# Expert rows weighted as they leave PSUM and added in DRAM into two accumulators

### Which function is being tuned?

```python
scores = sigmoid(einsum('ed,btd->bte', gate_w, x)) + gate_b
weights, indices = top_k(scores, 4)
weights = weights / weights.sum(-1, keepdims=True)
shared_out = silu(x @ w1_shared) * (x @ w3_shared) @ w2_shared      # 256 -> 176 -> 256
router_probs = (weights[..., None] * one_hot(indices, 16)).sum(-2)
h3 = silu(einsum('btd,edc->btec', x, w1_routed) * einsum('btd,edc->btec', x, w3_routed))
experts_out = einsum('btec,ecd->bted', h3, w2_routed)
return shared_out + einsum('bted,bte->btd', experts_out, router_probs)
```

### What was edited?

The combine weights of a token (16 floats) are stored behind its feature row in DRAM, so a gathered row is 272 floats. A one-hot vector of each block's expert picks the weight of every row by one summed product on VectorE, and the copy out of PSUM becomes a multiplication by that weight. The scatter is an adding one. Blocks of even number add into one accumulator of 1,024 rows and blocks of odd number into another; both are filled with zeros by one DMA beforehand. Before scatter i GpSimd waits until scatter i-2 has landed, and before a gather it waits also for the weight sum of the block that had the buffer. The tail reads two rows a token, in eight DMAs of two tiles and one accumulator each, and adds them in 16 plain operations. The nine operations that built the weights by slot are gone; two that build the one-hot vectors are new.

```diff
@@ -57,8 +57,9 @@
     out_v = out.rearrange("(t a) c d -> (a c) t d", a=BT)
 
 
-    feat = nc.dram_tensor("feature_rows", [NT, D], F32)
-    yrows = nc.dram_tensor("expert_rows", [NBT * P + TOPK1 * NT, D], F32)
+    feat = nc.dram_tensor("feature_rows", [NT, D + E1], F32)
+    PADS = -(-(NBT * P + NT) // NT) * NT
+    yrows = nc.dram_tensor("expert_sums", [PADS + 2 * NT, D], F32)
 
     top = ExitStack()
     with top:
...
@@ -164,7 +165,7 @@
         sparse = ExitStack()
         rows = sb("rows", [P, T, D], F32, sparse)
         ft = sb("ft", [P, T, KD, P], F32, sparse)
-        xg = [sb(f"xg{i}", [P, D], F32, sparse) for i in range(RING)]
+        xg = [sb(f"xg{i}", [P, D + E1], F32, sparse) for i in range(RING)]
         yb = [sb(f"yb{i}", [P, D], F32, sparse) for i in range(RING)]
         xT = [sb(f"xT{i}", [P, KD, P], F32, sparse) for i in range(2)]
         h1 = [sb(f"h1_{i}", [P, HID], F32, sparse) for i in range(2)]
...
@@ -187,12 +188,12 @@
         sparse = ExitStack()
         mov = sb("mov", [P, TK, 2, NBT], BF16, sparse)
         rhot = sb("rhot", [P, TK, P], BF16, sparse)
-        eqw = sb("eqw", [P, T, TOPK1, E1], F32, sparse)
+        ehot = sb("ehot", [P, NBT, E1], F32, sparse)
         sparse.close()
         under_w13 = sb("under_w13", [P, 3 * KD * NT], F32, ph2)
 
         sparse = ExitStack()
-        back1 = sb("back1", [P, T, TOPK1, D], F32, sparse)
+        back1 = sb("back1", [P, T, 2, D], F32, sparse)
         sparse.close()
         w13 = sb("w13", [P, KD, E1, 2 * HID], F32, ph2)
         ws13 = sb("ws13", [P, KD, 2 * HID], F32, ph2)
...
@@ -230,7 +231,8 @@
         ri = sb("ri", [P, TK], I32, ph2)
         bf = sb("bf", [P, TK], BF16, ph2)
         rf = sb("rf", [P, TK], BF16, ph2)
-        wts = sb("wts", [P, TK], F32, ph2)
+        sw = [sb(f"sw{i}", [P, 1], F32, ph2) for i in range(RING)]
+        wjunk = [sb(f"wjunk{i}", [P, E1], F32, ph2) for i in range(RING)]
         bsum = sb("bsum", [P, NBT], F32, ph2)
         hi128 = sb("hi128", [P, NBT], F32, ph2)
         sidx = sb("sidx", [P, NBT], I32, ph2)
...
@@ -457,6 +462,9 @@
                 sp.dma_start(wd_s[:, e], wd[e].rearrange("e i d -> i e d")).then_inc(s, 16)
 
             sp.wait_ge(s_x1, T)
+            sp.wait_ge(s_zero, 4)
+            sp.dma_start(yrows[PADS:, :].rearrange("(a p) d -> p a d", p=P),
+                         x1[:, T, :].unsqueeze(1).broadcast_to([P, 2 * T, D])).then_inc(s_zacc, 16)
             sp.dma_start(sel0[:], c_sel0.bitcast(BF16)).then_inc(s_sel, 16)
             for k in range(KD):
                 r, c = slice(k * P, (k + 1) * P), slice(k * HC, (k + 1) * HC)
...
@@ -469,13 +477,17 @@
 
             for t in range(T):
                 sp.wait_ge(s_rows, t + 1)
-                sp.dma_start(feat[t * P:(t + 1) * P, :], rows[:, t, :]).then_inc(s_feat, 16)
+                sp.dma_start(feat[t * P:(t + 1) * P, 0:D], rows[:, t, :]).then_inc(s_feat, 16)
+            sp.wait_ge(s_cw, 1)
+            sp.dma_start(feat[:, D:].rearrange("(t p) e -> p t e", p=P),
+                         comb[:, 0:T * E1].rearrange("p (t e) -> p t e", e=E1)).then_inc(s_feat, 16)
 
             for j in range(RING):
                 sp.wait_ge(s_put[j], 16 * ((NB + RING - 1 - j) // RING))
-            back_v = yrows[NBT * P:, :].rearrange("(k t p) d -> t p k d", k=TOPK1, t=T)
-            for t in range(T):
-                sp.dma_start(back1[:, t, :, :], back_v[t]).then_inc(s_back[t], 16)
+            back_v = yrows[PADS:, :].rearrange("(k t p) d -> p t k d", k=2, t=T)
+            for t in range(T // 2):
+                for k in range(2):
+                    sp.dma_start(back1[:, 2 * t:2 * t + 2, k, :], back_v[:, 2 * t:2 * t + 2, k, :]).then_inc(s_back[t], 16)
 
             for t in range(T):
                 sp.wait_ge(s_fin, t + 1)
...
@@ -1375,6 +1387,7 @@
 
                 if i >= RING:
                     pool.wait_ge(s_xT, i - RING + 1)
+                    pool.wait_ge(s_sw, i - RING + 1)
                 nc.gpsimd.indirect_dma_start(
                     xg[i % RING][:], None, feat[:, :],
                     bass.IndirectOffsetOnAxis(ap=gidx[:, i:i + 1].bitcast(U32), axis=0),
...
@@ -1383,15 +1396,18 @@
             def block_scatter(i):
 
                 pool.wait_ge(s_y, i + 1)
+                if i >= 2:
+                    pool.wait_ge(s_put[(i - 2) % RING], 16 * ((i - 2) // RING + 1))
                 nc.gpsimd.indirect_dma_start(
                     yrows[:, :], bass.IndirectOffsetOnAxis(ap=sidx[:, i:i + 1].bitcast(U32), axis=0),
-                    yb[i % RING][:], None,
+                    yb[i % RING][:], None, compute_op=ALU.add,
                 ).then_inc(s_put[i % RING], 16)
 
             def experts():
 
                 pool.wait_ge(s_gidx, 1)
-                pool.wait_ge(s_feat, 16 * T)
+                pool.wait_ge(s_feat, 16 * (T + 1))
+                pool.wait_ge(s_zacc, 16)
                 for i in range(RING + 3):
                     block_gather(i)
                 for i in range(NB):
...
@@ -1703,7 +1723,7 @@
                 dve.wait_ge(s_sig[1], 1)
                 choose(E, K, gbias, sig)
                 V.tensor_scalar(maskb[:, 0:T * E], rest[:, 0:T * E], NONE, None, ALU.is_equal).then_inc(s_mask, 1)
-                combine(E, score)
+                combine(E, score, s_cw)
 
                 dve.wait_ge(s_rank, 1)
                 rank = X0[:, 0:(T + 1) * E].rearrange("p (t e) -> p t e", e=E)
...
@@ -1742,16 +1762,16 @@
                 dve.wait_ge(s_slot, 1)
                 dve.wait_ge(s_hi, 1)
                 then(V.tensor_tensor(hi128[:], hi128[:], padrow[:], ALU.max))
-                then(V.tensor_tensor(sidx[:], hi128[:], X1[:, 0:n], ALU.add))
+                def parity(z, o):
+                    return z.rearrange("p (b o) -> p o b", o=2)[:, o, :]
+
+                V.tensor_tensor(parity(sidx[:], 0), parity(hi128[:], 0), parity(X1[:, 0:n], 0), ALU.add)
+                then(V.scalar_tensor_tensor(parity(sidx[:], 1), parity(hi128[:], 1), float(NT), parity(X1[:, 0:n], 1),
+                                            ALU.add, ALU.add))
                 V.tensor_scalar(gidx[:], sidx[:], NT - 1, None, ALU.bitwise_and).then_inc(s_gidx, 1)
-
-                for k in range(K):
-                    last = V.tensor_tensor(eqw[:, :, k, :], mp[:], topp[:, :, k:k + 1].broadcast_to([P, T, E]), ALU.is_equal)
-                then(last)
-                for k in range(K):
-                    last = V.tensor_tensor(eqw[:, :, k, :], eqw[:, :, k, :], per_expert(comb, E), ALU.mult)
-                then(last)
-                then(V.tensor_reduce(wts[:], eqw[:].rearrange("p t k e -> p (t k) e"), AX.X, ALU.add))
+                then(V.tensor_tensor(ehot[:], cst[:].unsqueeze(1).broadcast_to([P, n, E]),
+                                     iotab[:].unsqueeze(2).broadcast_to([P, n, E]), ALU.is_le))
+                then(V.tensor_tensor(ehot[:], ehot[:], bt3[:], ALU.subtract))
 
             def experts():
 
...
@@ -1759,7 +1779,15 @@
                     dve.wait_ge(s_dn, i + 1)
                     if k is not None:
                         dve.wait_ge(s_put[j], k)
-                    V.tensor_copy(yb[j][:], down_bank[j % 2][:, 0:D]).then_inc(s_y, 1)
+                    dve.wait_ge(s_sw, i + 1)
+                    V.tensor_scalar(yb[j][:], down_bank[j % 2][:, 0:D], sw[j][:], None, ALU.mult).then_inc(s_y, 1)
+
+                def block_weights(i, j, k, last_y):
+                    dve.wait_ge(s_xg[j], k)
+                    if last_y is not None:
+                        dve.wait_ge(s_y, last_y)
+                    V.scalar_tensor_tensor(wjunk[j][:], xg[j][:, D:], 1.0, ehot[:, bass.ds(i, 1), :].rearrange("p a e -> p (a e)"),
+                                           ALU.mult, ALU.mult, accum_out=sw[j][:]).then_inc(s_sw, 1)
 
                 def act_copy(i, j):
                     dve.wait_ge(s_aT, i + 1)
...
@@ -1768,6 +1796,9 @@
 
                 def group(i, n=RING, first=False):
                     for j in range(n):
+                        if n == RING or j < n - 1:
+                            block_weights(i + j + 1, (j + 1) % RING, 4 * i + 16 + 16 * (j == RING - 1),
+                                          None if first and j < RING - 1 else i + j - 2)
                         dve.wait_ge(s_h1, i + j + 1)
                         V.tensor_tensor(prod1[j % 2][:], h1[j % 2][:], qbanks[:, 2 + j % 2, HID:2 * HID],
                                         ALU.mult).then_inc(s_prod, 1)
...
@@ -1822,14 +1854,9 @@
                 V.tensor_tensor(x1[:, t, :], x1[:, t, :], xin[:, t, :], ALU.add)
             experts()
             for t in range(T):
-                dve.wait_ge(s_back[t], 16)
-                for k in range(TOPK1):
-                    r = V.scalar_tensor_tensor(x1[:, t, :], back1[:, t, k, :], wts[:, t * TOPK1 + k:t * TOPK1 + k + 1],
-                                               x1[:, t, :], ALU.mult, ALU.add)
-                    if k < TOPK1 - 1:
```

(22 more changed lines are left out.)

### What does the profiler show before the change?

How to read it: one execution, slowest core, us unless ns; L and a number is a source line. 1 busy time by engine, 2 the same in 40 slices (tenths; PEclk the granted TensorE clock), 3 DMA queues, 4 the chain that set the end, 5 groups by cost and what they waited for, 6 DMA issues and landing times.

```text
span 509.5 us, 7591 instructions
## 1 busy us (share of the span) xinstructions
PE 432.4 (85%) x2532; PEld 350.6 (69%) x2547; DVE 267.9 (53%) x632; ACT 193.3 (38%) x486; POOL 202.0 (40%) x221
## 2 busy tenths in 40 slices
PE   1689558999999999977799999998799999999800
PEld 0468547988989898976477777865477777777600
DVE  2787504657565575665433333569544444444447
ACT  3483410544344353325343333253344444444200
POOL 5422161112121112305355554014667777777500
PEclk9988675999999999989899999999899999999955
DMA  6860000000000000801998100110233333333266
GB/s 186 294 166 2 1 10 0 1 1 0 0 0 0 0 0 7 242 1 28 275 237 168 37 0 0 52 33 1 72 94 101 103 101 102 103 103 103 82 217 207
DMA packets 36841, 39.90 MB, mean 78 GB/s; under 512 B 5345, under 2 KB 31889, under 8 KB 36689
## 3 DMA queue, kind: packets, MB, share of 16 engines
q1 hardware_dynamic: 31649, 26.99, 19.4%
q0 software_dynamic: 5024, 12.59, 7.7%
q10 hardware_dynamic: 144, 0.00, 0.0%
HBM read 31.31 MB, written 8.26 MB: 78 GB/s over the span
## 4 chain that ended last, share of the span: by engine, by line
PE 73%; DVE 11%; DMA 5%; issue 4%; ACT 3%; POOL 3%; SPq 0%; DVEq 0%; POOLq 0%; ACTq 0%
PE qbanks L857 11%; PE bank L876 8%; PE bank L490 7%; PE bank L492 7%; PE bank L491 7%; PE bank L529 5%; PE qbanks L490 5%; PE qbanks L492 4%; PE qbanks L491 4%; DVE x L1827 3%; PE bank L520 2%; PE qbanks L847 2%; PE bank L866 2%; PE bank L546 1%; DMA wqkv<-in_L_ffn_wq 1%
## 5 line engine op out<-in xcount | busy, mean ns | idle before, releaser
L857 PE MATMUL qbanks<-w,xT 128*128 x188 | 64.9, 468 | 0.5 <-ACT xT L1188 0.5
L1386 POOL DMA_INDIRECT expert_rows<-yb,sidx x47 | 46.3, 986 | 21.1 <-DVE yb L1762 10.7
L1378 POOL DMA_INDIRECT xg<-feature_rows,gidx x47 | 45.9, 976 | 16.3 <-issue 11.9
L876 PE MATMUL bank<-w_s,aT 88*128 x188 | 49.5, 386 | 1.4 <-DVE aT L1766 1.4
L876 PEld LDWEIGHTS bank<-w_s,aT 88*128 88x128 f32 x188 | 36.0, 192 | 14.2 <-issue 1.9
L1772 DVE TENSOR_TENSOR prod<-h,qbanks 128x176 f32<-128x176 f32 x47 | 15.9, 338 | 54.4 <-ACT h L1196 54.4
L1314 POOL TENSOR_TENSOR qk<-qk,rot 128x512 f32<-128x512 f32 x16 | 20.4, 1275 | 59.4 <-DVE rot L1475 59.4
L857 PEld LDWEIGHTS qbanks<-w,xT 128*128 128x128 f32 x188 | 32.8, 195 | 11.0 <-issue 1.3
L490 PE MATMUL bank<-wo_h,oT_h 128*128 128x256 f32 x128 | 38.5, 301 | 0.7 <-DVE oT_l L1603 0.7
L492 PE MATMUL bank<-wo_h,oT_l 128*128 128x256 f32 x128 | 36.4, 284 | 0.0
L491 PE MATMUL bank<-wo_l,oT_h 128*128 128x256 f32 x128 | 36.3, 284 | 0.0
(11 more groups left out here) (236 smaller groups left out, 1088.6 us busy)
## 6 DMA issues: line engine op xcount, KB each, us to landing
w<-in_L_ffn_w_routed SPq DMA_DIRECT2D x4, 1408.0 KB
back<-expert_rows SPq DMA_DIRECT2D x8, 512.0 KB, 7.3
w_s<-in_L_ffn_w_routed SPq DMA_DIRECT2D x2, 1408.0 KB
wqkv<-in_L_ffn_wq SPq DMA_DIRECT2D x4, 512.0 KB, 6.7
wo_raw<-in_L_ffn_wo SPq DMA_DIRECT2D x4, 512.0 KB, 4.5
wa<-in_L_ffn_qnorm_w SPq DMA_DIRECT2D x1, 1024.0 KB, 9.7
wg_s<-in_L_ffn_wg SPq DMA_DIRECT2D x2, 512.0 KB, 5.5
wu_s<-in_L_ffn_wu SPq DMA_DIRECT2D x2, 512.0 KB, 6.7
```

Source lines behind the costliest of these rows:

```text
L857: last = pe.matmul(qbanks[:, 2 + i % 2, 0:2 * HID], xT[i % 2][:, k, :], w13[:, k, bass.ds(e, 1), :].rearrange("p a n -> p (a n)"), start=k ...
L876: last = pe.matmul(down_bank[i % 2][:, 0:D], aT[i % 2][0:HC, k, :], w2_s[0:HC, k, bass.ds(e, 1), :].rearrange("p a n -> p (a n)"), start=k ...
L1378: nc.gpsimd.indirect_dma_start(xg[i % RING][:], None, feat[:, :], bass.IndirectOffsetOnAxis(ap=gidx[:, i:i + 1].bitcast(U32), axis=0),).th ...
L1386: nc.gpsimd.indirect_dma_start(yrows[:, :], bass.IndirectOffsetOnAxis(ap=sidx[:, i:i + 1].bitcast(U32), axis=0), yb[i % RING][:], None,).t ...
```

### How long did it take before?

| | before |
|---|---|
| median of 3 runs | 508.94 us (508.25 to 512.93) |
| the profiled execution's own time | 511.3 us |
| its span | 509.5 us |
| TensorE busy | 432.4 us (85%) |
| VectorE busy | 267.9 us (53%) |
| ScalarE busy | 193.3 us (38%) |
| GpSimd busy | 202.0 us (40%) |
| share of TensorE in the chain that ended last | 73% |
| share of VectorE in it | 11% |
| share of DMA in it | 5% |

### What was expected?

TensorE was taken to pace the loop at about 2.49 us a block, GpSimd as full, so only the tail gains: 8.8 - 1.5 - 0.2, about 7 us less, 502 us. It predicted 502.5 us, range 498 to 513 us.

### Faster or slower?

New time over old: 1.0435, so slower.

The changed kernel took 531.38 us (median; 530.52 to 534.74) against 509.01 us of the kernel before in the same runs: a ratio of 1.0435, with a 95% interval of 1.0365 to 1.0506. It is slower by 22.4 us. The profiled executions span 530.0 and 509.5 us.

A forecast was written before the change was run, and what follows sets the result against it.

The forecast's parts named there:

- GpSimd is as full: Block loop: 40 scatters and 38 gathers take 76.4 us of 100 us, the 23.8 us between them nearly all issue.
- how much two more waits a block would cost: Block loop, GpSimd: two added waits at perhaps 0.05 us each make 2.57 us a block 2.67, mostly taken up by the rings.
- the price of the scatter on GpSimd: Block loop: a scatter was taken to hold GpSimd about 1.0 us.
- The landing of a scatter: End of the loop: the last scatter, now adding in DRAM, lands 1.5 us later than its 2.4 us, an estimate.
- The wait for the scatter two before: Block loop: two blocks are 5.0 us, so an adding scatter may take some 4.5 us to land before slowing the loop.
- The tail, 8.8 us less: After the last landing: 16 plain adds take about 7.0 us in place of 15.8 us for 32 weighted adds.
- the sums read back land ahead of the adds: Tail: the two sums are half the bytes and should land before VectorE's adds; no separate time given.
- VectorE's new work: Block loop: one small sum a block in VectorE's idle time; rows leave PSUM in one operation, as before.
- The slot indices: Slot index computation: one more small operation, 0.2 us.
- The zeroing and the store of the weights: Ahead of the block loop: both fit into earlier slack, with no time added.
- The strongest way to the other side: Block loop: adding scatter lands in 6 us, 3.1 us a block, 28 us less 7 us, 530 us; slower by over 1%: 0.25.

### Why was the prediction wrong?

The main cause of the measured outcome is GpSimd's own time for an adding scatter. The instruction holds it for 1.59 us instead of 0.99 us, and GpSimd had no time to spare. A gather, a scatter and two gaps of 0.30 us took it 2.57 us a block against TensorE's 2.49 us; the buffers took up the small lag, and after the last gather GpSimd had caught up (1.1 to 2.0 us idle before each of the last four scatters). With the adding scatter a block takes it 3.19 us, and TensorE waits for gathered rows. Put alone into the kernel before, with no new wait, no wider rows and the old tail, it made 510.28 us into 535.56 us; with plain scatters put back into the changed kernel, and nothing else altered, it took 501.95 us (it then overwrites rows where it should add them). The longer time belongs to the instruction and not to a queue that filled up: the first adding scatter, with no other ahead of it, already held GpSimd for 1.62 us. Why the instruction is longer was not tried; its packets of one row, where the plain one has packets of four, fit it.

The steps of the prediction, one by one:

- "GpSimd is as full" as TensorE in the loop: right, and it is why a longer scatter could not hide. But from it came only the question how much two more waits a block would cost, and they cost nothing: the gaps stayed at 0.30 us.
- The step that failed was the price of the scatter on GpSimd: it "holds GpSimd about 1.0 us", carried over from the plain scatter as if adding changed only what happens after the issue. It holds it for 1.59 us. This term was missing from the sum: 0.60 us for each of 47 scatters is 28 us of GpSimd's time (74.4 us busy in place of 46.3), and the stretch from the first gather to the last landing grew by 27.0 us.
- The landing of a scatter, put at 1.5 us more with no row for it: near in size. The median went from 2.4 to 3.8 us, and the last one, which ends the loop, from 2.40 to 3.54 us, 1.1 us more. Both count from the start of the instruction; from its end a median scatter landed after 1.4 us before and after 2.2 us now.
- The wait for the scatter two before was to cost nothing while an adding scatter lands within 4.5 us. In the body of the loop that held, and in the kernel before the wait alone made no difference (510.14 against 510.28 us). The prediction missed that it binds when the gathers have ended and a backlog of scatters is left: two of them then take 4.4 us (3.7 us to land and 0.7 us to see it), against 3.7 us without the wait. The seven last steps took 15.40 us with it and 13.06 us without, so 2.3 us. With plain scatters and this wait in the kernel before, only one scatter of the last eight came late by it, by 0.6 us, and then GpSimd waited for VectorE's rows as before.
- The tail, 8.8 us less: right. From the last landing to the end the span is 8.9 us shorter (21.86 to 12.95 us), and with plain scatters the whole changed kernel gained 8.3 us. That the sums read back land ahead of the adds held but for one wait of 0.42 us.
- VectorE's new work, one small sum a block in its idle time and one operation for the rows out of PSUM: it cost the loop nothing. That operation grew from 425 to 484 ns, and with plain scatters 40 scatters still fitted into 100 us.
- The slot indices, one more operation for 0.2 us: it cost 0.06 us (0.55 us from the first of them to the last one's start, 0.49 us before), since the two halves overlap.
- The zeroing and the store of the weights were to fit into slack: they did. The zeroing took 8.3 us to land beside the start of the first mixture, and the experts' first product with the selection matrix was released by ScalarE's copy, not by the load queued behind it.
- The strongest way to the other side named 530 us, by an adding scatter that needs 6 us to land and so spaces the blocks by 3.1 us. The time and the spacing came out nearly so (531.38 us and 3.19 us), but by luck, as the mechanism was another: landing took 3.8 us, and the spacing came from the issuing side.

The range of 498 to 513 us thus held the kernel without the adding (501.95 us), but not the one with it. The Trainium skill, in "DMA: Bandwidth & Descriptors", section "Anatomy of one DMA — SWDGE (gpsimd) path", puts most of a transfer's fixed 2 us down to the write's receipt and calls the generation of descriptors small and variable. By that, the growth was to be looked for in the landing. Here the instruction grew by 0.60 us and the landing by 1.4 us, and it was the instruction that counted, since GpSimd began the next one only after it.

### What carries over to other kernels?

Before an indirect transfer changes its kind, ask how long the issuing engine is held by one, apart from how long it takes to land, and compare the sum of its instructions and gaps in one round with the pace of the slowest engine. An engine whose round (2.57 us here) is as long as that of the pacing engine (2.49 us) has no room for a longer instruction, even if its share of the whole span is only 40%. A wait that is free in the steady loop should be looked at again at the loop's end, where a backlog is worked off.

### What did the runs show of the hardware?

- An indirect scatter of 128 rows of 1 KB with an add to DRAM held GpSimd for 1.59 us, a plain one for 0.99 us. It went out as about 125 packets of one row, the plain one as 32 packets of four rows, and it landed 3.8 us after its start instead of 2.4 us. The busy share of the queue rose from 31.6% to 50.9% though fewer bytes moved (8.15 MB against 10.21 MB in 100 us).
- Gathered rows of 1,088 B instead of 1,024 B cost GpSimd next to nothing: with plain scatters beside them 971 ns against 970 ns.
- GpSimd leaves about 0.30 us between two such transfers. A short add of 0.50 us placed between them cost 0.37 us, since a part of it lay in this gap. One wait more ahead of a scatter, and one more ahead of a gather, left the gap as it was (0.30 to 0.32 us).
